# Small weights in one transfer, D times xs on VectorE, more zero tiles, new slots

**Trace summary.** How to read it: one execution, slowest core, us unless ns; L and a number is a source line. 1 busy time by engine, 2 the same in 40 slices (tenths; PEclk the granted TensorE clock), 3 DMA queues, 4 the chain that set the end, 5 groups by cost and what they waited for, 6 DMA issues and landing times.

```text
span 675.6 us, 13873 instructions
## 1 busy us (share of the span) xinstructions
PE 629.8 (93%) x4728; PEld 574.7 (85%) x4728; DVE 509.9 (75%) x834; ACT 485.2 (72%) x1271; POOL 491.7 (73%) x364
## 2 busy tenths in 40 slices
PE   8879999889799998899989998999989999998996
PEld 7779899788688997799978987899968888997996
DVE  2778887998788979887898979877886777745233
ACT  1577968979999788788889788788797678602110
POOL 0058796789979887789789987698888988932322
PEclk9979999999989999999999999999999999999999
DMA  7401103112134344453344434463245554324772
GB/s 239 155 24 48 48 25 98 47 49 70 48 85 127 116 103 140 118 168 114 118 144 135 138 103 127 133 179 110 90 147 149 168 165 143 106 72 149 223 241 63
DMA packets 36655, 79.83 MB, mean 118 GB/s; under 512 B 5149, under 2 KB 15882, under 8 KB 36586
## 3 DMA queue, kind: packets, MB, share of 16 engines
q1 hardware_dynamic: 35360, 78.58, 38.3%
q10 hardware_dynamic: 1226, 0.37, 0.2%
HBM read 77.95 MB, written 0.98 MB: 117 GB/s over the span
## 4 chain that ended last, share of the span: by engine, by line
PE 62%; DVE 14%; ACT 11%; issue 7%; POOL 4%; DMA 1%; ACTq 0%; DVEq 0%; POOLq 0%
PE pM L701 10%; PE pGG L674 9%; PE pXX L616 8%; PE pYY L632 8%; DVE hs L1236 7%; ACT da L930 6%; PE pGG L682 5%; PE pYY L634 4%; PE pXX L618 3%; ACT dT L943 3%; POOL hc L1387 2%; PE pF L544 2%; DVE pF L1162 2%; DMA convb<-conv_b 1%; PE pXX L610 1%
## 5 line engine op out<-in xcount | busy, mean ns | idle before, releaser
L1387 POOL TENSOR_TENSOR hc<-hs,cb 128x768 f32<-128x768 f32 x192 | 348.2, 1826 | 51.9 <-DVE hs L1236 33.1
L1236 DVE TENSOR_TENSOR_SCAN hs<-da,pXX 128x384 f32<-128x384 f32 x342 | 315.8, 945 | 80.7 <-PE pXX L618 61.2
L930 ACT ACTIVATE da<-dt,aneg 128x191 f32<-128x191 f32 x768 | 278.6, 444 | 1.6 <-DVE dt L1170 1.6
L632 PE MATMUL pYY<-idn,hc 128*128 128x128 f32 x768 | 154.7, 284 | 0.9 <-POOL hc L1387 0.7
L1399 POOL TENSOR_TENSOR hm<-hm,rwb 128x384 f32<-128x384 f32 x64 | 64.0, 1002 | 88.1 <-DVE hm L1248 84.1
L616 PE MATMUL pXX<-idn,dT 128*128 128x128 f32 x576 | 115.6, 283 | 11.8 <-DVE hs L1236 10.9
L632 PEld LDWEIGHTS pYY<-idn,hc 128*128 128x128 f32 x768 | 121.6, 201 | 2.7 <-POOL hc L1387 2.0
L943 ACT ACTIVATE dT<-uT,bt 128x384 f32<-128x384 f32 x192 | 106.6, 605 | 0.0
L634 PE MATMUL pYY<-idn,hc 128*128 128x128 f32 x384 | 105.4, 274 | 0.0
L616 PEld LDWEIGHTS pXX<-idn,dT 128*128 128x128 f32 x576 | 70.7, 142 | 37.3 <-issue 24.8
L701 PE MATMUL pM<-dn_w,hm 128*96 128x192 f32 x512 | 92.6, 327 | 1.4 <-POOL hm L1399 1.4
(11 more groups left out here) (196 smaller groups left out, 724.0 us busy)
## 6 DMA issues: line engine op xcount, KB each, us to landing
gu_w<-wgu SPq DMA_DIRECT2D x64, 384.0 KB, 3.4
cb<-c_dram SPq DMA_DIRECT2D x64, 384.0 KB, 3.7
dn_w<-wd SPq DMA_DIRECT2D x64, 192.0 KB, 2.7
rwb<-rw_dram SPq DMA_DIRECT2D x64, 192.0 KB, 3.8
xb<-x SPq DMA_DIRECT2D x4, 192.0 KB, 4.7
inw<-in_w SPq DMA_DIRECT2D x1, 576.0 KB, 5.0
out<-outb SPq DMA_DIRECT2D x4, 144.0 KB, 2.3
outw<-out_w SPq DMA_DIRECT2D x1, 288.0 KB, 7.5
```

The source lines that it names most:

```text
L632: pe.matmul(y_sum[c][:, 0:128], hc[:, v % HC, e, 0:TA, a], idn[:, 0:128], start=(first and a == 0), stop=(last and a == 1), is_transpose=T ...
L930: act.activation(da[:, v % DA, a * T + 1:(a + 1) * T], dt[:, b % 2, c, 1:T], ACT.Exp, scale=aneg[:, c, n:n + 1]).then_inc(s["da_ready"], 1)
L1236: dve.tensor_tensor_scan(hs[:, v % HS, at], da[:, v % DA, at], (pG + pX)[x_bank(2 * v + e)][:, 0:2 * T], 0.0, ALU.mult, ALU.add).then_inc( ...
L1387: pool.tensor_tensor(hc[:, v % HC].rearrange("p e t a -> p e a t"), hs[:, v % HS].rearrange("p (e a t) -> p e a t", e=2, a=2), cb[:, G % C ...
```

**Old kernel.**

| what | value |
| --- | --- |
| time, median of 3 runs (lowest to highest) | 675.98 us (674.72 to 676.71) |
| the profiled execution: its time, its span | 677.44 us, 675.6 us |
| busy share of the span: TensorE, VectorE, ScalarE, GpSimd | 93%, 75%, 72%, 73% |
| chain that ended last: TensorE, VectorE, ScalarE, issue | 62%, 14%, 11%, 7% |
| granted clock of TensorE, 20 to 40 us; 40 to 60 us; 60 to 180 us | 0.96; 0.87; 1.00 |
| issue to landing: lnw, lnb, convw, convb | 6.1, 6.6, 6.9, 8.9 us |

**Task.**

```python
h = patches(x) @ W + b                              # 4 images, 192 tokens, E = 192
xn = layernorm(h) * ln_w + ln_b                     # the Mamba block
xc, z = split(xn @ in_proj_w.T)                     # 384 channels each
xs = silu(causal_conv4(xc, conv_w) + conv_b)
dtp, B, C = split(xs @ x_proj_w.T)                  # 12, 64 and 64 columns
dt = softplus(dtp @ dt_proj_w.T + dt_proj_b)
for t in range(192):                                # 384 channels x 64 states
    hst = exp(dt[t] * -exp(A_log)) * hst + dt[t] * B[t] * xs[t]
    y[t] = sum(hst * C[t])
y = (y + xs * D) * silu(z)
h1 = layernorm(h + (h + y @ out_proj_w.T))
rw = top8_softmax(h1 @ router_w.T)                  # 64 experts
out = layernorm(h1 + sum_e rw[e] * ((silu(h1 @ wg[e]) * (h1 @ wu[e])) @ wd[e]))
```

**Modification.** Five small weights and D come in one array `small` and one transfer, and the scaling of D waits for that group and no longer for the last one. For images 0 to 2, D times xs is added by VectorE in PSUM before the gate; image 3 keeps the product with `dskip`. There are more zero tiles at two places of the head, and fewer in the tail (`NORM_FILL`). Weighing, down products and loads of an expert group have a lowest slot of their own, and loads move from 0 to 4 slots behind the group's begin. The tables of slots change.

```diff
-GROW = 3
+GROW = 5
-NORM_FILL = 4
-MOE_STEPS = (35, 40, 48, 53, 60, 65, 72, 76, 80, 84, 89, 93, 98, 107, 112, 118)
-MOE_LAST = (35, 38, 42, 47, 51, 55, 59, 63, 67, 71, 75, 79, 83, 88, 93, 98)
-QUAD_AT = dict(gu0=0, gu1=1, gu2=2, tanh=4, gate=5, up=5, weigh=4, dn0=8, dn1=5, load=0)
+ROUTED = 40
+NORM_FILL = 2
+MOE_STEPS = (35, 40, 48, 53, 60, 65, 71, 76, 80, 84, 89, 93, 98, 107, 112, 120)
+MOE_LAST = (35, 38, 42, 47, 51, 55, 59, 63, 67, 71, 76, 80, 84, 88, 93, 98)
+QUAD_AT = dict(gu0=0, gu1=1, gu2=2, tanh=4, gate=5, up=5, weigh=4, dn0=8, dn1=5, load=4)
...
-SP_AT = dict(x=33, rw=35, out=39, c=71)
-SP_EARLY = dict(x=8, c=46)
+SP_AT = dict(x=28, rw=31, out=42, c=71)
+SP_EARLY = dict(x=9, c=38)
...
 def quad_at(mb, q, piece):
-    return 2 * (mb + 1) * STEPS + (MOE_STEPS if mb < NB - 2 else MOE_LAST)[q] + QUAD_AT[piece]
+    at = (MOE_STEPS if mb < NB - 2 else MOE_LAST)[q] + QUAD_AT[piece]
+    if piece in ("weigh", "dn0", "dn1", "load"):
+        at = max(at, ROUTED + 2 * q + QUAD_AT[piece] - QUAD_AT["weigh"])
+    return 2 * (mb + 1) * STEPS + at
...
-                   "w_in_proj": [(inw, in_w), (lnw, ln_w), (lnb, ln_b), (convw, conv_w), (convb, conv_b)],
+                   "w_in_proj": [(inw, in_w), (small, small_w)],
-                   "w_tail": [(outw, out_w), (rw_w, router_w), (dsk, d_skip)]}
+                   "w_tail": [(outw, out_w), (rw_w, router_w)]}
...
                 if b == 0:
-                    keep_clock(pX[1], 3)
+                    keep_clock(pX[1], 5)
...
             def back_y(b, cs):
-                if b == 0:
+                if b == NB - 1:
                     pe.wait_ge(s["skip_ready"], 3)
-                if b == NB - 1:
...
-                    pe.matmul(o, dskip[:, c, :], xs[:, b % 2, c, 0:T], start=True, stop=False, skip_group_check=True)
-                    pe.matmul(o[:, TA:T], yT[:, c, 128:256], idn[:, 128:128 + TB], start=False, stop=True,
+                    if b == NB - 1:
+                        pe.matmul(o, dskip[:, c, :], xs[:, b % 2, c, 0:T], start=True, stop=False, skip_group_check=True)
+                    pe.matmul(o[:, TA:T], yT[:, c, 128:256], idn[:, 128:128 + TB], start=(b < NB - 1), stop=True,
...
                     if v == 0:
+                        keep_clock(pG[1], 10)
                         turn_u(0, (2,))
...
-            act.wait_ge(s["w_tail"], 16 * len(WEIGHTS["w_tail"]))
             act.mul(dsk_half[:, :], dsk[:, :], 0.5).then_inc(s["half_ready"], 1)
...
             def take_y(b, c):
+                if b < NB - 1:
+                    if b == 0:
+                        dve.wait_ge(s["half_ready"], 1)
+                    dve.scalar_tensor_tensor(back_tile(b, c), xs[:, b % 2, c, :], dsk_half[:, c:c + 1], back_tile(b, c),
+                                             ALU.mult, ALU.add).then_inc(s["y_skip"], 1)
+                    dve.wait_ge(s["y_skip"], 3 * b + c + 1)
                 dve.scalar_tensor_tensor(yg[:, c, :], back_tile(b, c), 0.5, gate[:, b % 2, c, :], ALU.mult,
                                          ALU.mult).then_inc(s["y_taken"], 1)
```

More of the change, by code:

```diff
@@ new lines @@
+NORM_FILL = 2
+MOE_STEPS = (35, 40, 48, 53, 60, 65, 71, 76, 80, 84, 89, 93, 98, 107, 112, 120)
+MOE_LAST = (35, 38, 42, 47, 51, 55, 59, 63, 67, 71, 76, 80, 84, 88, 93, 98)
+QUAD_AT = dict(gu0=0, gu1=1, gu2=2, tanh=4, gate=5, up=5, weigh=4, dn0=8, dn1=5, load=4)
+PE_AT = dict(y01=3, y2=5, out_proj=15, h1T=20, router=22, wT=28, embed0=34, embed1=27, hnT=39, in0=43, in1=47, in2=51,
+             in3=35, in4=57, in5=56, x_proj=62, b_proj=63, dt0=65, dt12=69, uT01=85, uT2=84)
+PE_EARLY = dict(embed0=1, embed1=6, hnT=20, in0=26, in1=24, in2=30, in3=29, in4=42, in5=45, x_proj=47, b_proj=47, dt0=57,
+                dt12=50, uT01=79, uT2=79)
@@ new lines @@
+ACT_AT = dict(y01=1, y2=2, h1=21, h1T=19, lexp=25, rwT=30, out=45, hn=39, hnT=44, z0=52, conv=57, z12=55, x_proj=66,
+              dt0=70, dt12=62, copy0=78, copy12=86, uT01=83, uT2=86)
+ACT_EARLY = dict(hn=16, hnT=25, z0=38, conv=40, z12=49, x_proj=47, dt0=60, dt12=58, copy0=71, copy12=81, uT01=82, uT2=83)
+DVE_AT = dict(y01=5, y2=6, res=18, h1=7, logit=24, top=23, route=26, sum=36, out=29, h=36, hn=31, conv01=49, conv2=55,
+              z0=55, xs=63, z12=62, poly0=72, poly12=79)
+DVE_EARLY = dict(h=12, hn=12, conv01=30, conv2=38, z0=42, xs=37, z12=49, poly0=62, poly12=71)
@@ L63 @@
 POOL_AT = dict(h1=17, hn=35, out=34)
-POOL_EARLY = dict(hn=16)
-SP_AT = dict(x=33, rw=35, out=39, c=71)
-SP_EARLY = dict(x=8, c=46)
+POOL_EARLY = dict(hn=12)
+SP_AT = dict(x=28, rw=31, out=42, c=71)
+SP_EARLY = dict(x=9, c=38)
 def log1p_coefficients():
@@ L170, in wait, with vit_mamba_moe @@
             self.engine.wait_ge(self.sem, self.n)
-def vit_mamba_moe(nc, x, tok_w, tok_b, ln_w, ln_b, in_w, conv_w, conv_b, xp_w, dtp_w, a_log, d_skip, out_w, router_w,
-                  wgu, wd, ident, out):
+def vit_mamba_moe(nc, x, tok_w, tok_b, small_w, in_w, xp_w, dtp_w, a_log, out_w, router_w, wgu, wd, ident, out):
     with ExitStack() as ctx:
@@ L186, in vit_mamba_moe @@
         tokb = sb("tokb", [TT, 1, E])
-        lnw = sb("lnw", [EK, 2])
-        lnb = sb("lnb", [EK, 2])
+        small = sb("small", [128, 10 + NC * CONV])
+        lnw, lnb = small[0:EK, 0:2], small[0:EK, 2:4]
+        convb, dsk = small[:, 4:7], small[:, 7:10]
+        convw = small[:, 10:].rearrange("p (c k) -> p c k", c=NC)
         inw = sb("inw", [EK, 2, 2 * NC * 128])
-        convw = sb("convw", [128, NC, CONV])
-        convb = sb("convb", [128, NC])
         xpw = sb("xpw", [128, NC, R + 128])
@@ L195, in vit_mamba_moe @@
         aneg = sb("aneg", [128, NC, N])
-        dsk = sb("dsk", [128, NC])
         dsk_half = sb("dsk_half", [128, NC])
@@ L267, in vit_mamba_moe @@
             dtr_ready c_out bt_ready dtp_done vabs_ready vexp_ready vmax_ready u_ready dt_first dt_copied uT_done uT_copied dT_act
-            dT_pool x_made da_ready scan_done hc_done y_added yT_copied y_back y_taken op_done tail_rstd h1_ready h1T_done
+            dT_pool x_made da_ready scan_done hc_done y_added yT_copied y_back y_skip y_taken op_done tail_rstd h1_ready h1T_done
             h1T_ready rt_done logit_ready nmax_ready lexp_ready wrep_ready wT_done rwT_ready rw_out sum_taken gu_done
@@ L1489 @@
     gu_rest = gu[128:].transpose(2, 0, 1, 3, 4).reshape(128, QUADS, 256)
+    small = np.zeros((128, 10 + NC * CONV), np.float32)
+    small[:EK, 0:2], small[:EK, 2:4] = a[p + "ln_w"].reshape(2, EK).T, a[p + "ln_b"].reshape(2, EK).T
+    small[:, 4:7], small[:, 7:10] = a[p + "conv_b"].reshape(NC, 128).T, a[p + "D"].reshape(NC, 128).T
+    small[:, 10:] = chunks(a[p + "conv_w"].reshape(NC * 128, CONV), NC).reshape(128, NC * CONV)
     arrays = {
@@ L1493 @@
         "tok_b": np.broadcast_to(a["L0_tok_b"], (TT, 1, E)),
-        "ln_w": a[p + "ln_w"].reshape(2, EK).T,
-        "ln_b": a[p + "ln_b"].reshape(2, EK).T,
+        "small_w": small,
         "in_w": chunks(a[p + "in_proj_w"].T, 2),
-        "conv_w": chunks(a[p + "conv_w"].reshape(NC * 128, CONV), NC),
-        "conv_b": a[p + "conv_b"].reshape(NC, 128).T,
         "xp_w": chunks(np.concatenate([xp[R + N:], xp[:R], xp[R:R + N:2], xp[R + 1:R + N:2]]).T, NC),
@@ L1501 @@
         "a_log": chunks(a[p + "A_log"], NC),
-        "d_skip": a[p + "D"].reshape(NC, 128).T,
         "out_w": chunks(a[p + "out_proj_w"].T, NC),
```

**Estimate beforehand.** The prediction took the kernel as bound by a late weight transfer in the head and by TensorE between the scans: 676.0 - 3.2 - 0.7 - 1.0 - 0.5 = 670.6 us, with a range of 666.0 to 676.0 us.

**Effect.** The edit saved 1.0% of the run time.

The changed kernel took 669.30 us, the median of 4 runs (668.83 to 671.59), against 675.35 us before on the same chip (674.66 to 676.71): ratio 0.990, 95% interval 0.9865 to 0.9935. On another chip, beside two experiments, it took 670.41 us against 676.53 us: ratio 0.9904 (0.9876 to 0.9932). The gain is 6.1 us in both. The profiled execution took 669.13 us, its span is 667.3 us.

The account below looks back on a forecast made before the run.

Parts of the forecast that it names:

- D on VectorE: Between scans: 9 dskip products leave TensorE (3.5 us), VectorE gets 9 operations (3.1 us), mostly hidden; net gain 1 us.
- The slots: Other slots of the tables: their effect could not be summed and was put at zero, plus or minus 3 us.
- The head's wait: In the head, the cast to hnT waits for convb's transfer; one transfer instead saves 3.0 to 3.4 us, summed as 3.2.
- The slower projection: Second projection in the head, 2.56 us against the third's 1.57 us; less waiting and more zero tiles gain 0.7 us.
- The zero tiles before the last turn of u: In the head, they fill an idle wait of TensorE; the clock kept behind them may give 0.5 us.
- that doubt: At the last turn of u, ScalarE's decays lead, so the kept clock might not give its 0.5 us.
- the new `GROW`: In the slot tables: claimed to change no value, since the other bound in the minimum is always lower.

**Why the prediction came out as it did.**

The gain was forecast at 5.4 us and measured at 6.1 us, but that the sum came so near is luck. Of the 5.4 us, 4.4 us were put on the one transfer and the zero tiles, which alone gave nothing clear of noise, and nothing on the new slots, which earned the most. Where a place in the kernel is named by a scan below, it is one of the 384 scans that every version runs in the same order, 96 to an image, counted from 0; how much sooner it starts than in the trace of before says how far a version is ahead there.

**The cause of the gain.** The two parts that earn it are the new slots and D on VectorE. The slots took the ratio to before from 1.0014 to 0.9957 when added to transfer and zero tiles, and from 0.9972 to 0.9928 when added to D: 3.8 and 3.0 us. By themselves they took 675.03 us against 675.84 us, which is not clear of noise (ratio 0.9968 to 1.0011; among runs of like granted clock they were 3.2 and 1.6 us ahead), so most of what they earn was measured beside another part. D on VectorE alone gave 1.9 us (674.67 against 676.53 us), and 3.6 us on top of all else, where the two runs compared stood on different chips and their intervals allow 1.3 to 5.9 us. Transfer and zero tiles gave nothing by themselves (ratio 1.0014), and 1.6 us on top of the rest, with intervals that overlap widely.

**The head's wait, forecast at 3.2 us: mis-sized, and the step that failed first.** The prediction took ScalarE's 3.4 us of idle time before the cast to hnT as the price of the late transfer. ScalarE and TensorE in the kernel before (start us, us, instruction, idle time before it):

```profile
8.33 0.26 ACT L969 ACTIVATE lexp<-warm 96x64 f32<-96x64 f32 x1
...
9.84 0.53 PE L460 MATMUL pGG<-idn,hn 96*96 96x96 f32 x4
...
12.00 0.91 ACT L807 ACTIVATE hnT<-pGG,lnb,lnw 96x192 f32<-96x192 f32 x2 [3.41 <-DMA convb<-conv_b]
```

The 3.41 us begin at 8.59 us, where ScalarE ended its last work. The transposes that the cast reads ended only at 10.37 us, so the input was not ready at 8.6 us, as the prediction had it, and at most 1.6 us hung on the transfer. In the changed kernel the one transfer landed at about 8.4 us, and the cast waited for the transposes until 10.7 us; in all six traces with one transfer it waited for them and for no transfer. And the profiled execution of before was a late one: in five traces with the old transfers the cast began at 11.23 to 12.06 us, 11.64 us in the mean, in six with one transfer at 10.11 to 11.87 us, 10.93 us in the mean. The difference is 0.7 us; that of the first scans is 0.9 us (31.66 and 30.78 us in the mean), with a spread of 2.7 and 1.8 us from trace to trace. Of this difference the time showed nothing: with the one transfer alone the kernel took 675.63 us against 675.84 us.

**The slower projection, forecast at 0.7 us: not a property of the kernel.** The prediction took the 2.56 us of the second projection, against 1.57 us of the third, as what TensorE's wait and too few zero tiles cost. With the new slots alone, and so with the old head, the projections ran at the full clock (start us, us, instruction, idle time before it):

```profile
12.66 1.54 PE L548 MATMUL pF<-hnT,inw 96*128 96x192 f32 x8 [1.75 <-ACT hnT L811]
14.04 1.46 PE L548 MATMUL pGG<-hnT,inw 96*128 96x192 f32 x8
15.34 1.46 PE L548 MATMUL pM<-hnT,inw 96*128 96x192 f32 x8
```

The second (pGG) took 1.46 us, and so it did in all ten traces but the one of before, four of them with the old transfers and without the zero tiles. In that one the granted clock was 0.83 from 10 to 20 us.

**The zero tiles before the last turn of u (`turn_u` in the diff), forecast at 0.5 us: nothing seen.** They lifted the granted clock there to 1.00, from 0.76 with the transfer alone and 0.51 before, and the time with them and the transfer was 676.65 us against 675.84 us. The chain of waits of before runs on ScalarE from 38.9 to 51.7 us, on its decays above all (start us, us, what):

```profile
39.25 1.37 ACT da L930 x4
...
43.94 2.87 ACT da L930 x8
...
48.27 2.38 ACT da L930 x7
```

So a faster TensorE had little to give there; the prediction had named that doubt.

**D on VectorE, forecast at a net 1.0 us: right in kind, too small.** The forecast set 3.5 us of TensorE's records against 3.1 us of VectorE's instructions, and let most of both hide behind the other. TensorE's records cost a little less than that (0.33 us a tile in the chain of waits, so 1.0 us an image and 3.0 us in all). VectorE's nine instructions cost more, 0.41 us each and 3.7 us in all, but took almost nothing back in the second and the third image. There the chain runs on TensorE, which in the kernel before is busy for 19.8 of the 20 us from 312 us on, and VectorE idles before its scans: with D alone on VectorE, its idle time before scans 192 to 215 fell from 6.6 to 5.1 us, and 0.98 us an image is left as gain. Around the first image's y, where no experts run yet, nothing is gained. So the traces show 2.0 us, and the time with D alone 1.9 us.

**The slots, forecast at zero, plus or minus 3 us: the largest term, missed.** The trace of before had a hint that the forecast left out, a wait of ScalarE of 3.9 us for GpSimd's piece of the second image's norm, which stood behind two products with C. With that one slot moved alone, the scans gained 0.95 us in image 0, and with it put back in the whole change they lost 1.1 to 1.5 us; the whole set of slots gains 3.1 to 3.5 us there in every trace that has it, and gives 0.6 to 1.0 us back between scans 132 and 192, beside the first experts. Which of the other slots make the remaining 2 us or so, and why some is given back, was not isolated. That the new `GROW` changes nothing follows from the code: the other bound in its minimum, `v + LEAD` with `LEAD` = 2, is never above it; no run changed it alone.

The method is in the Trainium skill, Perfetto Trace Analysis, section Optimization Strategy: find the gaps of the engine that one optimizes for, see what ends them, and make that start sooner or end faster. The run with the one slot of GpSimd moved bears it out for the wait of 3.9 us, and bounds it: the gap vanished whole and 0.95 us of it came out.

**What stays open.** From scan 102 to 126 every trace of before, of a part alone, and of transfer and zero tiles together has a stretch at half clock in image 1; the traces of at least the slots with D, or with transfer and zero tiles, have none there and gain 1.35 to 1.39 us on before between these scans. Windows of before, and of a second trace of the whole change (stretch, its length, busy us and instructions of TensorE, its weight loads, VectorE, ScalarE and GpSimd, then granted clock, DMA share, GB/s):

```profile
185.00:192.00 7.00, 7.00 (x33) 6.18 (x32) 5.23 (x16) 6.76 (x19) 3.20 (x3) 0.51 0.30 87
```

```profile
175.00:195.00 20.00, 16.43 (x126) 13.66 (x126) 17.02 (x34) 19.02 (x51) 18.20 (x13) 1.00 0.24 73
```

This may be a part of why all the parts together give more than the sum of the parts alone, 6.1 us against 1.9 us for D, 0.8 us for the slots and nothing for the rest by the medians. But each kernel was traced once, the whole change twice, and no run isolated it. It can't be why D gave 3.6 us on top of the rest and 1.9 us alone, as the kernel with all but D has no such stretch either; that difference lies within the intervals.

**What to carry to other kernels.**

An engine's idle time before an instruction begins where that engine ended its last work, not where the instruction's other inputs were ready: take the end of the last other input, and only what lies behind it is the price of the wait named. Even that is an upper bound on what closing the wait returns: a wait of 3.9 us, closed whole, gave 0.95 us here. Move work off the engine that the chain runs on without a gap, and look for an engine with idle time at that place: in two images it took the work for almost nothing, in the first there was nothing to gain. And read several executions before a term is built on one: the traced one lay 1.5 us from its median here, about as much as D on VectorE was worth alone.

**What the runs showed of the hardware that was not expected.**

The granted clock of one and the same program differs from run to run, and with it the time: ten runs of the kernel with the slots alone had mean clocks of 0.983 to 0.993 and times of 671.63 to 677.68 us, and the three at 0.990 or more were the three fastest. The same head had a clock of 0.83 from 10 to 20 us in the trace of before and 1.00 in that of the slots alone.

Where a stretch at half clock falls has a price that can be read. Four traces have a granted clock of 0.51 or 0.52 for some 3.5 us between 498 and 508 us: those of the one transfer alone, of D alone, of all but D, and one of the two of the whole change. From scan 312 to the last, the two of them with the old slots fell 1.6 us back against before, where the others with the old slots stayed within 0.03 us; the two with the new slots fell 1.4 us back, where the others with the new slots gained 0.3 us. So one such stretch cost 1.6 us there, and the two traces of the whole change, one with it and one without, show that it does not hang on the kernel alone.

TensorE's clock fell to 0.51 from 38 to 45 us in the kernel before, behind an idle wait of TensorE of 2.88 us. The Trainium skill, TensorE: Matmul & The Clock Gate, section What's actually happening, says that the clock is 1.2 GHz when the engine idles, and that the place of the change at a kernel's start varies between runs of the same kernel. This stretch agrees, and in the two traces of the whole change the places of such stretches differ. But idle time is not all: in the changed kernel the granted clock was 0.66 from 107 to 112 us, and in the 8 us up to 107.8 us TensorE was busy for 7.27 us.

Four small transfers issued one behind the other landed 6.1 to 8.9 us after their issue; one of 11 KB, with the same content and D, landed after 6.8 us. Yet with the four the cast began at 11.23 us in one execution, where it waited for TensorE and for none of them.
